# Moving one batch's token chain from the expert stage into the second attention of the next pass

## The chip, the cores and the metric

The kernel runs on 1 core of one Trainium2 chip. The metric is the device time of one execution in microseconds: the median of 3 runs of the kernel before is 898.42 us (895.74, 898.42 and 900.06). The profile is of one further execution, which took 900.84 us; its span, from the first to the last instruction, is 899.1 us.

## The reference

The input is x (4 batches, 64 channels, 128 time steps, 64 variables) and txt (4, 32, 64). Each batch is computed alone, through one layer:

```python
# 1 tokens: 8 patches of 16 steps, stride 8, real FFT, one projection -> 512 image tokens + 32 text tokens
h = tok(x, W);  h = concatenate([h, txt], axis=1)                    # (4, 544, 64)
# 2 first attention ("1"): one head of 64, relative bias, no mask
a = layernorm(layernorm(h));  q, k, v = split(a @ qkv_w + qkv_b)
o = (softmax(q k^T + rel_bias) * scale) v @ proj_w + proj_b
h = h + layernorm(o)
# 3 second attention ("2") on x2 = layernorm(h): 4 heads of 16, 2 key heads, rotary, causal mask
a = rmsnorm(x2);  x3 = x2 + softmax(mask(q k^T / 4)) v @ wo.T
# 4 experts: 8 experts of 170 hidden, best two by the router
f = rmsnorm(x3);  p = softmax(f @ router_w.T);  w = top2(p) / sum(top2(p))
y = x3 + sum_e w_e * (silu(f @ w1_e.T) * (f @ w3_e.T)) @ w2_e.T
out = h + y
```

## The kernel before

544 tokens make nine tiles (eight of 128, one of 32). Weights stay on the chip. The work of a batch is four pieces, each a list of steps; a step has a part on several engines, and every engine walks the same list and takes its own part of each step, in order. So the list (the plan) is the order of every engine's queue.

- **Token chain** of a batch: `tok` 0 to 2 (fp32 projection on TensorE from xs and xpad, lines 534, 845, 1232), `tokT` (transpose into h0, lines 544 and 840), `ln1a`, `ln1b`, `ln1c` (two layer norms in one: VectorE, a square on ScalarE, a gain and an inverse root on GpSimd, lines 1143 to 1151, 863, 1068, 1003), `turn1`, `qkv1` 0 to 4, `split1`, `stack1` 0 to 5 (operands of attention 1 in two bf16 halves, transposed into qt, qm, kt1, kt2; lines 554, 567, 1263, 873 to 877, 576, 883 and 889). In the lists of numbers it is TOK_X (`tok`), TOK_HEAD and TOK_TAIL.
- **Attention 1** of a batch (S1, T1, E1, V1, X1, O1 for each tile), then X_END (`ln2a` to `ln3c`) and HEADS (`ystart` to `stack2`), which make the operands of attention 2.
- **Attention 2** of a batch (S2, T2, E2, V2, X2, O2), then Y_MID (its projection, a norm, the router).
- **Experts** of a batch (`up` and `down`), with the output.

The program is five passes, with a barrier of all engines behind each: FIRST (weights, token chain of batch 0); START (attention 1 and X_END and HEADS of batch 0, token chain of batch 1); FULL, a hardware loop of two turns b = 0, 1 (attention 2 and experts of batch b; attention 1, X_END and HEADS of batch b+1; token chain of batch b+2); LAST1 (the same with b = 2 and no token chain); END (attention 2 and experts of batch 3).

In FULL and LAST1 the two attentions are interleaved (A12) with attention 1 five tiles late, so that the first 104 steps are attention 2 alone. The helper `place` puts side lists between the steps of a main list, at positions written out by hand. TOK_AT puts the three `tok` steps behind the last O2, among the rest of attention 1; NEXT_AT puts `tokT` to `stack1` among the `up` and `down` steps; X_AT puts X_END and HEADS there; in START, START_AT mixes the whole token chain with X_END and HEADS.

An S2 step is one matmul into one of two score banks (line 671, with a mask matmul of line 674 on the diagonal), whose maximum VectorE takes (line 1299) before the bank is free again. An E2 step is a few matmuls into one of two other banks (line 692), which ScalarE turns into exponentials (line 922). The steps of JOBS (all transposes and projections, T2 among them) take turns in banks 6 and 7, and each waits until the one two before has been read. At the start of a pass with a token chain SyncE loads the batch's x into xs (line 374, two transfers of 1024 KB in the profile's count) and the last time step into xpad (line 376); the text (line 447) waits in FULL and START until h0 has been used (s_h1).

## Time and profile before

| | us |
|---|---|
| runs (3) | 895.74 / 898.42 / 900.06 |
| the profiled execution | 900.84 |
| its span | 899.1 |
| mean granted TensorE clock | 0.866 of full |

| engine | busy us | share of the span | instructions |
|---|---|---|---|
| TensorE matmul | 677.9 | 75% | 6975 |
| VectorE | 515.6 | 57% | 1240 |
| ScalarE | 350.6 | 39% | 823 |
| GpSimd | 137.4 | 15% | 251 |

A share is a mean over five passes of different make-up. In the rows further down, PE is TensorE's matmul, PEld its weight load, DVE VectorE, ACT ScalarE, POOL GpSimd, SP SyncE. PEclk is the granted clock, where 1.00 is 2.4 GHz and 0.50 is 1.2 GHz. An fp32 matmul of the program is two records.

### The profile page before, as it was taken

To read this page: it belongs to the slowest core of one execution; us is meant where nothing else is said; L and a number is where in the kernel's file an instruction comes from. 1 tells how busy PE (TensorE), PEld (TensorE's weight loads), DVE (VectorE), ACT (ScalarE), POOL (GpSimd) and SP (SyncE) were. 2 spreads that over 40 slices of the span, in tenths; PEclk is the share of its full clock that TensorE was granted. 3 is DMA by queue.
4 is the path that set the end of the run, shared out by engine and by line. 5 is a ranking of instruction groups with operands and counts; after the bars stand their busy time and mean duration, and the time that the engine had idled before them with its cause. 6 is when DMAs were issued, how large, how long until landed. Compare 5 with 4: busy or idle time off the path is not lost. (4 is left out here: it accounts for less than half of the span.)

```text
span 899.1 us, 17762 instructions
## 1 busy us (share of the span) xinstructions
PE 677.9 (75%) x6975; PEld 473.8 (53%) x6991; DVE 515.6 (57%) x1240; ACT 350.6 (39%) x823; POOL 137.4 (15%) x251
## 2 busy tenths in 40 slices
PE   6647972587997588587997688687997587875596
PEld 6325641345665376345665377445665375453276
DVE  0553435475544768475544768665545877753566
ACT  0223323535633345345532434345643351454331
POOL 4130025000103231000112231000113310001100
PEclk9957995579999889879997788869997899798699
DMA  9405000050000000320000000000000000000000
GB/s 174 85 0 96 2 1 1 3 94 1 2 1 1 1 1 1 66 45 1 2 1 1 1 1 1 13 2 2 1 3 1 1 1 13 1 1 2 1 1 13
DMA packets 23848, 14.40 MB, mean 16 GB/s; under 512 B 14426, under 2 KB 23642, under 8 KB 23770
## 3 DMA queue, kind: packets, MB, share of 16 engines
q1 hardware_dynamic: 16426, 10.86, 6.6%
q10 hardware_dynamic: 7344, 2.42, 1.7%
q8 instruction: 59, 0.97, 0.5%
q14 instruction: 19, 0.16, 0.1%
HBM read 12.19 MB, written 1.09 MB: 15 GB/s over the span
## 5 line engine op out<-in xcount | busy, mean ns | idle before, releaser
L1299 DVE TENSOR_REDUCE pmax<-bank 128x1 f32<-128x512 f32 (+14 forms) x288 | 152.4, 537 | 121.7 <-PE bank L674 56.4
L922 ACT ACTIVATE pt<-bank 128x512 f32<-128x512 f32 (+4 forms) x328 | 141.2, 462 | 114.8 <-PE bank L640 39.5
L746 PE MATMUL bank<-ht_m,wt_hi 128*128 128x384 bf16 (+3 forms) x264 | 90.4, 349 | 38.4 <-DVE hid L1461 38.1
L764 PE MATMUL bank<-w2s,hid 128*128 128x128 f32 (+4 forms) x792 | 107.0, 280 | 4.5 <-DVE hid L1461 4.4
L764 PEld LDWEIGHTS bank<-w2s,hid 128*128 128x128 f32 (+2 forms) x792 | 102.6, 192 | 11.0 <-DVE hid L1461 5.9
L963 ACT ACTIVATE silu<-bank 128x384 f32<-128x384 f32 (+2 forms) x132 | 60.8, 463 | 113.7 <-PE bank L747 112.9
L671 PE MATMUL bank<-fk,fq 128*32 128x352 bf16 (+6 forms) x232 | 87.5, 382 | 22.6 <-PEq L1492 10.5
L1461 DVE TENSOR_TENSOR hid<-bank,silu 128x384 f32<-128x384 f32 (+2 forms) x132 | 67.1, 520 | 45.7 <-ACT silu L963 44.7
L747 PE MATMUL bank<-ht_m,wt_lo 128*128 128x384 bf16 (+3 forms) x264 | 89.3, 345 | 0.0
L692 PE MATMUL bank<-fqm,fk 128*128 128x128 bf16 (+1 forms) x720 | 69.8, 214 | 21.3 <-ACT pt L922 19.2
L692 PEld LDWEIGHTS bank<-fqm,fk 128*128 128x128 bf16 x720 | 44.4, 99 | 57.9 <-issue 47.0
L634 PE MATMUL bank<-qt,kt 128*128 128x128 bf16 (+1 forms) x324 | 62.5, 224 | 14.5 <-ACT qm L928 11.8
L746 PEld LDWEIGHTS bank<-ht_m,wt_hi 128*128 128x128 bf16 (+1 forms) x264 | 29.7, 112 | 62.2 <-DVE hid L1461 49.2
L1308 DVE CUSTOM_DVE_ANT_0 bank<-bank,relq 128x384 f32<-128x384 f32 (+6 forms) x60 | 33.3, 555 | 50.3 <-PE bank L611 49.9
L635 PE MATMUL bank<-qm,kt 128*128 128x128 bf16 (+1 forms) x324 | 62.0, 222 | 0.0
L1041 POOL TENSOR_SCALAR fqb<-rmax 128x4 bf16<-128x4 f32 (+1 forms) x36 | 8.7, 241 | 325.7 <-DVE rmax L1328 325.7
L650 PE MATMUL bank<-pt,v 128*64 128x128 f32 (+3 forms) x648 | 56.5, 283 | 0.5 <-ACT pt L922 0.5
L708 PE MATMUL bank<-pt,vf 128*32 128x128 f32 (+2 forms) x1440 | 46.6, 265 | 8.4 <-ACT pt L922 8.0
L634 PEld LDWEIGHTS bank<-qt,kt 128*128 128x128 bf16 x324 | 33.7, 104 | 28.8 <-ACT qm L928 16.7
L671 PEld LDWEIGHTS bank<-fk,fq 128*128 128x128 bf16 (+1 forms) x240 | 24.0, 101 | 44.1 <-issue 25.6
L650 PEld LDWEIGHTS bank<-pt,v 128*64 128x64 f32 (+1 forms) x648 | 37.2, 141 | 16.6 <-issue 11.0
L708 PEld LDWEIGHTS bank<-pt,vf 128*32 128x32 f32 (+1 forms) x1440 | 33.6, 113 | 15.7 <-issue 13.4
(241 smaller groups left out, 1246.9 us busy)
## 6 DMA issues: line engine op xcount, KB each, us to landing
xs<-in_x SPq DMA_DIRECT2D x8, 1024.0 KB, 11.0
hid<-in_w ACTq DMA_DIRECT2D x4, 320.0 KB
out_dram<-res SPq DMA_DIRECT2D x4, 192.0 KB, 2.3
pt<-bias_ext SPq DMA_DIRECT2D x1, 576.0 KB, 7.4
pt<-in_w ACTq DMA_DIRECT2D x1, 340.0 KB, 12.5
hid<-in_tok_w SPq DMA_DIRECT2D x1, 288.0 KB
out_dram<-res SPq DMA_DIRECT2D x4, 64.0 KB, 1.7
const<-in_const ACTq DMA_DIRECT2D x1, 244.5 KB, 3.1
```

Source lines behind the costliest of these rows:

```text
L634: nc.tensor.matmul(o, kt1[:, P * j:P * j + kw], qt[:, q0:q0 + w], start=True, stop=False)
L635: last = nc.tensor.matmul(o, kt2[:, P * j:P * j + kw], qm[:, q0:q0 + w], start=False, stop=(j > i))
L650: last = nc.tensor.matmul(bank[5][r0:r0 + C, 0:w], v1[0:kw, j, :], pt[0:kw, g % PT_RING, w * jj:w * jj + w], start=(j < 2), stop=(j >= NT ...
L671: last = nc.tensor.matmul(dst[0:w, 0:k1 - k0], fq[:, h // 2, q0:q0 + w], fk[:, h % 2, k0:k1], start=True, stop=not diag)
L692: last = nc.tensor.matmul(o, fk[:, h % 2, P * j:P * j + kw], fqm[:, h // 2, q0:q0 + w], start=True, stop=(j < i))
L708: last = nc.tensor.matmul(bank[4][32 * h:32 * h + 32, 0:w], vf[0:kw, j, h % 2, :], pt[0:kw, g % PT_RING, w * jj:w * jj + w], start=(j == 0 ...
L746: nc.tensor.matmul(dst, wt(wt_hi, first + c, r), ht_m[:, a:z], start=True, stop=False)
L747: last = nc.tensor.matmul(dst, wt(wt_lo, first + c, r), ht_m[:, a:z], start=False, stop=True)
L764: last = nc.tensor.matmul(dst[0:w, C * e0:C * (e0 + ne)], hid[0:r, t % 2, c, q0:q0 + w], w2s[0:r, C * blk:C * (blk + ne)], start=(c == 0), ...
L922: nc.scalar.activation(pt[0:kw, g % PT_RING, 0:m * w], bank[2 + g % 2][0:kw, 0:m * w], ACT.Exp, scale=scale_).then_inc(s_exp, 1)
L1299: nc.vector.tensor_reduce(parts[:, n:n + 1], bank[g % 2][0:w, 0:cols[1] - cols[0]], AX.X, ALU.max).then_inc(s_red, 1)
L1461: nc.vector.tensor_tensor(hid[0:r, t % 2, c, 0:z - a], bank[2 * pair(n) + 1][0:r, 0:z - a], silu[0:r, n % 3, 0:z - a], ALU.mult).then_inc( ...
```

## The change

The token chain of batch b+1 is taken from the pass before and put into the pass in which attention 1 of that batch runs: its 13 steps stand, by the new TOK_AT, between the first 90 steps of attention 2 of batch b. START has no token chain any more. The loop keeps its two turns; the pass behind it, LAST1, becomes a FULL pass with a token chain (batch 3). x is loaded one pass ahead: in START at its start (batch 1), in a FULL pass once `tok` 2 has been done on xs (batch b+2), on a semaphore of its own (s_xnext), ahead of the output's transfers on SP. The waits on h0 and on the end of attention 1 go, since the chain's buffers are free at a pass's start; the clearing of two rows of qm (line 1275) is now announced to TensorE (s_clear). X_AT, the positions of X_END and HEADS among the expert steps, is set wider.

```diff
--- before.py
+++ after.py
@@ -200,18 +200,14 @@
 LAST_A2 = A12.index([("O2", A2_TILES[-1])]) + 1
 
 MID_AT = [2, 6, 14, 18, 24, 30, 36]
-TOK_AT = [0, 16, 30]
-X_AT = [0, 3, 6, 8, 10, 13, 14, 16, 18, 20, 23, 26, 29]
-NEXT_AT = [19, 21, 25, 28, 30, 32, 32, 35, 39, 43]
+TOK_AT = [4, 12, 20, 30, 34, 40, 46, 54, 60, 66, 74, 82, 90]
+X_AT = [0, 3, 6, 9, 12, 14, 17, 20, 23, 26, 29, 32, 36]
 WEIGHTS_AT = [0, 2, 3, 4, 4, 5, 6, 8, 9, 10]
-START_AT = [0, 2, 5, 7, 9, 10, 12, 13, 13, 13, 13, 13, 13]
-A12_END = A12[:LAST_A2] + place(A12[LAST_A2:], (Y_MID, MID_AT))
-A12_TOK = A12[:LAST_A2] + place(A12[LAST_A2:], (Y_MID, MID_AT), (TOK_X, TOK_AT))
+ATTENTION = place(A12[:LAST_A2], (TOK_X + TOK_HEAD + TOK_TAIL, TOK_AT)) + place(A12[LAST_A2:], (Y_MID, MID_AT))
 
 ORDER_FIRST = [[("fold", 0)]] + TOK_X + place(TOK_HEAD + TOK_TAIL, (WEIGHTS, WEIGHTS_AT))
-ORDER_START = A1 + place(X_END + HEADS, (TOK_X + TOK_HEAD + TOK_TAIL, START_AT))
-ORDER_FULL = A12_TOK + place(MOE + MOE_END, (X_END + HEADS, X_AT), (TOK_HEAD + TOK_TAIL, NEXT_AT))
-ORDER_LAST1 = A12_END + place(MOE + MOE_END, (X_END + HEADS, X_AT))
+ORDER_START = A1 + X_END + HEADS
+ORDER_FULL = ATTENTION + place(MOE + MOE_END, (X_END + HEADS, X_AT))
 ORDER_END = A2 + Y_MID + MOE + MOE_END
 
 
@@ -390,7 +386,7 @@
             return {W_QKV2: P, W_WO: C, W_ROUTER: NE}.get(k) or rows_of((k - W_ONE) % NC)
 
 
-        s_txt, s_xload = sem("s_txt"), sem("s_xload")
+        s_txt, s_xload, s_xnext, s_clear = sem("s_txt"), sem("s_xload"), sem("s_xnext"), sem("s_clear")
         s_dve, s_pool = sem("s_dve"), sem("s_pool")
         s_job = sem("s_job")
         s_taken = [sem("s_taken0"), sem("s_taken1")]
@@ -417,7 +413,7 @@
         def chunk_cols(t):
             return t * CW, min((t + 1) * CW, TOK)
 
-        def run_pass(plan, by, b_tok):
+        def run_pass(plan, by, b_tok, b_load):
 
 
             has_tok, has_y, has_end = "tok" in plan.names, "up" in plan.names, "ln2a" in plan.names
@@ -439,10 +435,8 @@
                         sp.dma_start(dft[:, :], A["dft"]).then_inc(s_w, 16)
                         sp.dma_start(w_raw[:, :, :], wv).then_inc(s_w, 16)
                     if has_tok:
-                        load_x(sp, b_tok, s_xload)
-                        if has_end:
-                            sp.wait_ge(s_h1, 1)
                         if is_first:
+                            load_x(sp, b_tok, s_xload)
                             sp.wait_ge(s_zero, 1)
                         sp.dma_start(h0[0:TXT, FULL, :], A["txt"][b_tok]).then_inc(s_txt, 16)
                     if is_first:
@@ -461,6 +455,11 @@
 
                         sp.wait_ge(s_ext, 48)
                         sp.dma_start(rel[:, :], bass.AP(ext.tensor, 0, [[1, P], [1, BIAS_W]])).then_inc(s_rel, 16)
+                    if b_load is not None:
+                        if has_tok:
+                            sp.wait_ge(s_job, plan.job["tok", 2] + 1)
+                        load_x(sp, b_load, s_xnext)
+                        sp.wait_ge(s_xnext, 64)
                     if has_y:
                         sp.wait_ge(s_res, 6)
                         sp.dma_start(out[by][0:6 * P, :].rearrange("(i p) c -> p i c", p=P), res[:, 0:6, :]).then_inc(s_out, 16)
@@ -523,10 +522,9 @@
 
 
                     def tok(g):
-                        if g == 0:
+                        if g == 0 and is_first:
                             pe.wait_ge(s_xload, 64)
-                            if is_first:
-                                pe.wait_ge(s_tokc, 1)
+                            pe.wait_ge(s_tokc, 1)
                         o, _ = job("tok", g)
                         for q in range(HALF):
                             dst = o[:, :].rearrange("p (u v) -> p u v", v=V) if g < 2 else o[:, 0:V]
@@ -603,6 +601,7 @@
 
                     def S1(i, n):
                         if i == n == 0 and plan.before("stack1", "S1"):
+                            pe.wait_ge(s_clear, 1)
                             for k in range(6):
                                 taken(pe, "stack1", k)
                         w, q0, (k0, k1) = tokens(i), P * i, a1_s(i)[n]
@@ -835,8 +834,6 @@
 
                     def tokT(_):
                         o, _, s = job("tokT", 0)
-                        if has_end:
-                            act.wait_ge(s_h1, 1)
                         nc.scalar.copy(h0[:, 0:FULL, :], o[:, :].rearrange("p (i c) -> p i c", c=C)).then_inc(s, 1)
 
                     def tok(g):
@@ -1242,8 +1239,6 @@
                         if is_first:
                             dve.wait_ge(s_zero, 1)
                             dve.wait_ge(s_par, 16 * 9)
-                        if has_end:
-                            dve.wait_ge(s_xl, 1)
                         center(h0)
 
                     def ln1b(_):
@@ -1270,9 +1265,8 @@
 
                     def stack1(k):
 
-                        if k == 0 and "E1" in plan.names:
-                            dve.wait_ge(s_st, plan.exps)
-                            nc.vector.memset(qm[C:C + 2, :], 0.0)
+                        if k == 0 and not is_first:
+                            nc.vector.memset(qm[C:C + 2, :], 0.0).then_inc(s_clear, 1)
 
                     def split2(_):
                         dve.wait_ge(s_fqk_hi, 1)
@@ -1492,12 +1486,12 @@
             nc.all_engine_barrier()
 
 
-        run_pass(Plan(ORDER_FIRST), None, 0)
-        run_pass(Plan(ORDER_START), None, 1)
+        run_pass(Plan(ORDER_FIRST), None, 0, None)
+        run_pass(Plan(ORDER_START), None, None, 1)
         with nc.Fori(0, B - 2) as b:
-            run_pass(Plan(ORDER_FULL), b, b + 2)
-        run_pass(Plan(ORDER_LAST1), B - 2, None)
-        run_pass(Plan(ORDER_END), B - 1, None)
+            run_pass(Plan(ORDER_FULL), b, b + 1, b + 2)
+        run_pass(Plan(ORDER_FULL), B - 2, B - 1, None)
+        run_pass(Plan(ORDER_END), B - 1, None, None)
 
 
 def constants():
```

How the queues stand now. The line numbers of the changed kernel are a few lower: L670, L532, L681 and L1293 answer to L671, L534, L682 and L1299.

TensorE, first steps of a FULL pass (pmax's score matmuls fk,fq; mask matmuls; the transposes of T2 fqb), before:

```order
L671 MATMUL bank0<-fk,fq 32x352
L671 MATMUL bank1<-fk,fq 32x352
L671 MATMUL bank0<-fk,fq 32x352
L674 MATMUL bank0<-mask_s,identb 32x32
L671 MATMUL bank1<-fk,fq 32x352
L671 MATMUL bank0<-fk,fq 32x352
L671 MATMUL bank1<-fk,fq 32x352
L674 MATMUL bank1<-mask_s,identb 32x32
```

The same place now:

```order
L670 MATMUL bank0<-fk,fq 32x352
L670 MATMUL bank1<-fk,fq 32x352
L670 MATMUL bank0<-fk,fq 32x352
L673 MATMUL bank0<-mask_s,identb 32x32
L670 MATMUL bank1<-fk,fq 32x352
L532 MATMUL bank6<-xs,w_tok 128x512 x4
L670 MATMUL bank0<-fk,fq 32x352
L670 MATMUL bank1<-fk,fq 32x352
L673 MATMUL bank1<-mask_s,identb 32x32
```

The first quarter of the token projection (four fp32 matmuls of 512 columns) now stands behind the fourth score matmul; the second stands behind the twelfth, ahead of the first T2.

VectorE in the same pass now, from its start (pmax are the score maxima, h_feat the sum of the projection's halves):

```order
L1293 TENSOR_REDUCE pmax<-bank0 32x1
L1293 TENSOR_REDUCE pmax<-bank1 32x1
L1293 TENSOR_REDUCE pmax<-bank0 32x1
L1293 TENSOR_REDUCE pmax<-bank1 32x1
L1229 TENSOR_TENSOR h_feat<-bank6,h_feat 64x64x7
L1293 TENSOR_REDUCE pmax<-bank0 32x1
L1293 TENSOR_REDUCE pmax<-bank1 32x1
```

Before, twelve maxima stood there without a break; now the fifth waits behind the sum of h_feat.

VectorE in the first third of the experts (hid is the product that frees a pair of banks, gate_m the router's arithmetic, stat_x and sq the norm `ln3b`), before:

```order
L1461 TENSOR_TENSOR hid<-bank1,silu 128x384
L1150 TENSOR_REDUCE stat_x<-sq 128x9
L1151 TENSOR_SCALAR stat_x<-stat_x 128x9
L1375 TENSOR_SCALAR stat_x<-stat_x 128x9
L1376 RECIPROCAL stat_x<-stat_x 128x9
L1377 TENSOR_TENSOR stat_x<-stat_x 128x9
L1378 TENSOR_SCALAR stat_x<-stat_x 128x9
L1379 TENSOR_TENSOR stat_x<-stat_x 128x9
L1461 TENSOR_TENSOR hid<-bank3,silu 80x384
L1438 TENSOR_TENSOR gate_m<-gate_m,gate_e 128x72
```

The same place now:

```order
L1455 TENSOR_TENSOR hid<-bank1,silu 128x384
L1455 TENSOR_TENSOR hid<-bank3,silu 80x384
L1432 TENSOR_TENSOR gate_m<-gate_m,gate_e 128x72
L1433 TENSOR_TENSOR gate_s<-gate_s 128x9
L1434 TENSOR_SCALAR gate_s<-gate_s 128x9
L1435 RECIPROCAL gate_s<-gate_s 128x9
L1436 TENSOR_TENSOR gate_w<-gate_m,gate_s 128x72
L1455 TENSOR_TENSOR hid<-bank3,silu 128x384
L1147 TENSOR_REDUCE stat_x<-sq 128x9
```

The norm's seven instructions no longer stand between the last two products of the first third, but behind the first product of the second third.

## Rows read from the trace of the kernel before

**Rows 1.** Windows, by pass; after the busy times: granted clock, DMA share, GB/s.
```profile
73.60:178.00 104.40, 68.20 (x634) 46.27 (x637) 45.98 (x117) 36.09 (x83) 21.52 (x31) 0.75 0.12 22
178.00:378.80 200.80, 157.39 (x1715) 109.90 (x1720) 124.52 (x296) 86.68 (x200) 29.61 (x52) 0.92 0.08 16
378.80:581.20 202.40, 164.19 (x1715) 115.05 (x1720) 124.77 (x296) 84.67 (x198) 29.61 (x52) 0.88 0.06 10
581.20:760.60 179.40, 144.96 (x1628) 102.16 (x1632) 114.61 (x276) 75.00 (x179) 26.39 (x50) 0.90 0.01 3
```

**Rows 2.** Windows, LAST1: to the last O2, to the first up, experts.
```profile
581.20:662.80 81.60, 71.39 (x953) 45.46 (x956) 48.65 (x127) 39.51 (x99) 6.44 (x29) 0.89 0.01 2
662.80:692.50 29.70, 23.04 (x295) 17.19 (x292) 14.17 (x40) 11.14 (x29) 7.96 (x12) 0.87 0.01 2
692.50:760.60 68.10, 50.53 (x385) 39.51 (x384) 51.79 (x110) 24.35 (x52) 11.98 (x9) 0.93 0.02 5
```

**Rows 3.** Windows, the last two stages of FULL b = 0, then of b = 1.
```profile
257.60:295.90 38.30, 30.97 (x330) 21.42 (x330) 15.67 (x42) 12.27 (x31) 7.98 (x12) 0.91 0.00 1
295.90:378.80 82.90, 56.91 (x448) 43.97 (x448) 60.58 (x127) 35.05 (x71) 15.18 (x11) 0.91 0.05 11
458.40:499.10 40.70, 33.70 (x330) 23.41 (x330) 15.74 (x43) 12.32 (x31) 7.97 (x13) 0.85 0.00 1
499.10:581.20 82.10, 60.93 (x448) 47.16 (x448) 60.75 (x127) 34.00 (x70) 15.18 (x11) 0.85 0.02 4
```

**Rows 4.** Timeline of START: start, us, instruction [idle before].
```profile
122.17 0.33 DVE L1320 TENSOR_SCALAR qkv<-bank,rec,scale 32x63 f32<-32x63 f32 x1
...
127.15 0.58 ACT L845 COPY h_feat<-bank 64x512 f32<-64x512 f32 x1 [5.66 <-PE bank L534]
127.84 0.63 DVE L1232 TENSOR_TENSOR h_feat<-bank,h_feat 64x448 f32<-64x448 f32 x1 [5.34 <-ACT h_feat L845]
128.38 0.73 DVE L1353 TENSOR_TENSOR qkv<-qkv,par 128x567 f32<-128x567 f32 x1
...
152.02 1.39 POOL L1068 TENSOR_TENSOR hn<-xc,par 128x576 f32<-128x576 f32 x1
152.17 2.17 DVE L1393 TENSOR_TENSOR rope<-rope 128x864 f32<-128x864 f32 x1 [2.09 <-POOL rope L1098]
...
161.65 1.28 DVE L1291 COPY fk<-bank 64x640 bf16<-64x640 bf16 x3
...
175.59 1.09 ACT L883 COPY kt<-bank 66x640 bf16<-66x640 bf16 x2 [0.35 <-PE bank L576]
```

**Rows 5.** Timeline of the loop's back edge.
```profile
374.78 1.28 ACT L933 ACT_TABLE_LOAD   x1 [4.60 <-PEq L1492]
378.78 0.77 PE L671 MATMUL bank<-fk,fq 128*32 128x352 bf16 x2 [8.58 <-issue]
```

**Rows 6.** Windows, attention 2 alone, split where the clock rises (b = 0, LAST1).
```profile
178.00:190.00 12.00, 9.41 (x51) 3.37 (x53) 8.82 (x17) 2.38 (x6) 0.45 (x2) 0.51 0.99 176
190.00:219.50 29.50, 24.72 (x427) 16.22 (x424) 18.90 (x41) 16.38 (x39) 1.83 (x8) 1.00 0.02 3
581.20:599.50 18.30, 15.70 (x154) 6.77 (x156) 13.38 (x25) 4.22 (x12) 0.92 (x4) 0.50 0.01 1
599.50:624.80 25.30, 20.41 (x321) 13.61 (x321) 14.75 (x34) 14.71 (x33) 1.38 (x6) 1.00 0.01 2
```

**Rows 7.** Timeline, TensorE: tok 0 and 1 in FIRST and in START.
```profile
24.42 9.59 PE L534 MATMUL bank<-xs,w_tok 128*128 128x512 f32 x16 [2.19 <-DVE w_tok L1167]
121.86 8.68 PE L534 MATMUL bank<-xs,w_tok 128*128 128x512 f32 x16
130.38 1.00 PE L534 MATMUL bank<-xpad,w_tok 128*128 128x64 f32 x8
```

**Rows 8.** Windows, START, tok from its first record.
```profile
121.86:124.60 2.74, 2.74 (x5) 1.19 (x5) 0.48 (x2) 0.00 (x0) 0.00 (x0) 0.50 0.03 6
124.60:131.00 6.40, 6.40 (x21) 3.22 (x19) 2.35 (x5) 1.44 (x3) 0.81 (x1) 0.97 0.00 0
```

**Rows 9.** Timeline of LAST1's experts.
```profile
706.06 1.40 POOL L1068 TENSOR_TENSOR hn<-xc,par 128x576 f32<-128x576 f32 x1 [5.98 <-DVE xc L1145]
706.62 0.93 DVE L1419 TENSOR_TENSOR gate_w<-gate_p,gate_s 128x72 f32<-128x72 f32 x1
711.67 0.50 PE L746 MATMUL bank<-ht_m,wt_hi 128*128 128x384 bf16 x1 [6.45 <-DVE hid L1461]
711.96 0.53 PE L747 MATMUL bank<-ht_m,wt_lo 128*128 128x384 bf16 x1
716.33 0.33 PE L747 MATMUL bank<-ht_m,wt_lo 128*128 128x384 bf16 x1
```

**Rows 10.** One line: its forms and times (ns).
```profile
L1393 DVE TENSOR_TENSOR rope<-rope x4: 1057/1058/2165, 152.2 to 730.2; 128x864 f32<-128x864 f32 x4
```

**Rows 11.** DMA issues: KB each, us from issue to landing.
```profile
xs<-in_x SPq DMA_DIRECT2D x8, 1024.0 KB, 11.0
```

## The prediction

> **What bounds the kernel now.** I read the windows by pass first, because the change moves one kind of work from pass to pass. From first matmul to first matmul START takes 104.4 us, the two FULL passes 200.8 and 202.4, LAST1 179.4 [rows 1]. LAST1 is FULL without a token chain, so a chain costs 21.4 and 23.0 us there. The busy times of the two kinds of pass differ by 12.4 us on PE, 9.9 on DVE, 11.7 on ACT and 3.2 on POOL (157.39 against 144.96, and so on): that is the chain's work. In price it is nearly the sum of two engines, so little of it lies beside other work.
>
> Then the stages. LAST1's experts hold PE for 50.5 of 68.1 us and DVE for 51.8: neither is full, each waits for the other [rows 2]. The `tok` steps lengthen the stage ahead of the experts from 29.7 to 38.3 and 40.7 us with 7.9 us more of PE; the rest of the chain lengthens the experts from 68.1 to 82.9 and 82.1 [rows 2, 3]. Of the 82.9, 4.0 is the loop's back edge: ACT starts its next pass at 374.78, PE at 378.78, its idle time put down to issue [rows 5]. So the chain's rest costs 82.9 - 4.0 - 68.1 = 10.8 us and 14.0 us there, mean 12.4.
>
> Where the chain goes, attention 2 alone, PE is busy 24.7 of 29.5 us at full clock, DVE 18.9, ACT 16.4 [rows 6]: PE at 84%, in a chain of short alternations with DVE (score, maximum) and ACT (scores, exponentials). The first 12.0 us of b = 0 and the first 18.3 us of LAST1 run at 1.2 GHz.
>
> **What goes.** In both kernels there are three chains behind FIRST: in START, FULL, FULL before, and in FULL, FULL, FULL after. So the question is the price of a chain in each place. The two FULL passes fall back to LAST1's 179.4: 21.4 + 23.0 = 44.4 us, of which the back edge's 4.0 stays, since there still is one: 40.4.
>
> START: the last O1 ends at 122.50 and the stage now runs to 178.00, 55.5 us. `ln2a` starts late, at 128.38, since DVE first waits for the `tok` projection. From there the trace's own chain of X_END and HEADS ends with the last copy of fk at 161.65 + 1.28 = 162.93: 34.6 us [rows 4]. (The merged row holds three of four copies.) In it I take out 1.1 us, as one DVE rope instruction took 2.17 beside the token chain's gain on POOL, against 1.06 elsewhere [rows 4, 10], and 0.4 for smaller intrusions: 33.1. Behind the last copy comes the barrier: 175.59 + 1.09 = 176.68 to 178.00, 1.3 us. START then ends at 122.5 + 0.1 + 33.1 + 1.3 = 157.0, 21.0 us earlier. Bounds: 18 (the chain has further waits of its own) and 23.
>
> The rows bear out the Trainium skill's page "SBUF — State Buffer", section "SBUF: two separate sides": a DVE instruction with two SBUF inputs and a POOL instruction that reads SBUF exclude each other for a whole instruction. One more place is L1419's 0.93 us beside the same POOL gain [rows 9]. By that rule the moved gain wouldn't hold the score maxima, whose input is in PSUM, but the chain's own two-input DVE instructions could hold POOL's max_row ahead of T2, by 0.8 us each time they meet. The sum puts nothing for it.
>
> Removed in all: 40.4 + 21.0 = 61.4 us. Each of the three new chains may cost 61.4 / 3 = 20.5 us before the change loses.
>
> **What comes, per pass.** First `tok`. Its first sixteen records took 9.59 us from a low clock in FIRST and 8.68 in START, the last eight 1.00 [rows 7]. At a pass's start the clock is at 1.2 GHz [rows 6], so 9.6 + 0.9 = 10.5 us of solid PE. Behind each of the first two, the next maximum waits for ACT's copy (0.58) and DVE's sum (0.63) of h_feat [rows 4], while only two score banks are left to PE: 1 us each. That is 12.5. Against it stands the clock: in START it rose 2.7 us into this work [rows 8], in FIRST, with 0.9 us more for the same sixteen records, later still; I take 4.4. `tok` 0 would start some 2.6 us into the pass (an estimate: four score steps at 0.65 us, as DVE's maxima are 0.52 us each, 8.82 for 17, plus waits), so the rise would come near 7 us instead of 18.3 in LAST1. What an earlier rise is worth, the trace shows: it came at 12.0 us in b = 0 and at 18.3 in LAST1, and the stretch took 41.5 against 43.6 us (12.0 + 29.5, 18.3 + 25.3) [rows 6], 0.33 us for each us. So 11.3 us earlier gives 3.7 back. Net 8.8. Bounds: 5 (PE's work at full clock, 7.9, partly in idle time) and 16 (both blocks at the low clock and no gain).
>
> The rise in START came within solid `tok` work, at 2.7 us [rows 8]; that in b = 0 and LAST1 came after 12.0 and 18.3 us of broken-up scores [rows 6]. The Trainium skill's page "TensorE: Matmul & The Clock Gate", section "What's actually happening", has the throttled clock as the default and activity as what releases it; the trace agrees. By it the gain holds in all three passes; without it the sum would be 3 x 3.7 = 11 us higher.
>
> The chain's rest, from b = 0's experts against LAST1's: 6.4 us of PE (56.9 - 50.5), DVE 8.8 (60.6 - 51.8), ACT 10.7 (35.1 - 24.4) [rows 2, 3]. In the experts it cost 12.4, with DVE at 76% before it came. In attention DVE is at 64% and ACT at 56% [rows 6], PE is fuller. In one place DVE stands still within a step: `ln1c` (two products, ACT's cast, a difference). I take 8, between 3 (half of PE's own work in its idle time, all else hidden) and 14 (the dearer of the two places in the experts). The five copies of `split1` and the eight of `stack1` hold ACT in bursts; the exponentials queue behind them, and E2 and V2 on PE behind those.
>
> The wider X_AT: in LAST1 PE stood 6.45 us until a hid product at 711.67, and its next matmuls took 0.53 us, against 0.33 later [rows 9]. The queue in front held `ln3b`'s seven DVE instructions, about 2 us. They now come one product later, behind the first-third's last. That takes up to 2 us from the stall and, if the clock doesn't fall, some 1.6 more (eight matmuls at 0.2). Bounds 3.6 gained and 1 lost (nothing gained, `stack2` ending later among the `down` steps); I take 2 gained.
>
> No cost: the load of x. It takes 11 us [rows 11], starts behind `tok` 2, and on SP only the output's transfers queue behind its wait, over 100 us later. TensorE no longer waits for it. s_clear is set by a memset some ten steps ahead of its use. If the load were late, nothing would wait before the next pass.
>
> Sum per pass: 8.8 + 8 - 2 = 14.8, times three 44.4. Change: 44.4 - 61.4 = -17.0. Against the profiled execution's own 900.84 us that is 883.8. This execution lies 2.4 us above the median of the runs, 898.42; I go half that way: 883.
>
> **Rivals.**
> 1. The chain hides well: token work fills PE's idle time and the other engines', `tok` 5.5 (near its lower bound), the rest 5, X_AT -2: 8.5 x 3 = 25.5, so 900.8 - 35.9 = 865. For it: DVE and ACT are idle a third of this stretch and more. Against: each queue is in order, and `tok` comes in solid blocks.
> 2. The same price wherever it stands: the mean of what FULL paid, (17.4 + 23.0) / 2 = 20.2, with no gain from X_AT: 60.6 against 61.4, so 900. For it: PE is as full there as in the experts. Against: part of the old price was the first third of the experts, where DVE was already late.
> 3. Slower: attention 2's alternation of scores and maxima is broken at `tok` 0 and 1 and then by every DVE and ACT block, and the clock rises no earlier. `tok` 12.5, the rest 12.4 as in the experts, X_AT nothing: 24.9 x 3 = 74.7, 13.3 us slower: 914. It decides once a pass pays more than 20.5. For it: two score banks only, PE idle only 16%. Against: the rise in START 2.7 us into `tok`, and DVE's 36% of idle time.
>
> **Chances.** Forecast (872 to 894) 0.56, rival 1 0.17, rival 2 0.13, rival 3 0.14. About 0.5% (4.5 us) is what a measurement of this kernel tells from no change, so below 893.9 is faster and above 902.9 slower. Forecast and rival 1 are faster, with a quarter of rival 2 at most: 0.76. The same: the rest of rival 2, 0.11. Slower: 0.13. The range takes in rival 1 and rival 2: 864 to 902, with rival 3 left out.
>
> **What would show it.** START near 83 us, from 104. Three FULL passes of about 194 each (179.4 + 14.8), the first with the back edge's 4 us more. The clock at 1.00 some 7 us into each FULL pass; if it stays at 0.50 beyond 12, the 3.7 is wrong. From a pass's start to the first S1 matmul 43.6 + 16.8 = 60 us; much above is rival 3, near 54 rival 1. In the experts no PE wait over 5 us for hid and 66 us in place of 68; if it is still 6.45, the X_AT term is wrong. The forecast as a whole is wrong if the three passes take over 200 us each.

## The result, and the profile after

| | us |
|---|---|
| before, median of 4 runs | 899.2 (895.74 to 900.06) |
| after, median of 4 runs | 915.05 (911.57 to 917.77) |
| ratio after / before | 1.018, interval 1.0135 to 1.0228 |
| the profiled execution of after, its span | 916.26, 914.5 |
| mean granted TensorE clock, before and after | 0.866, 0.862 |

The changed kernel is 1.8% slower. The forecast was 883 us, 17 us faster; the prediction was wrong, in its sign and by 32 us. 915 lies beside the time of rival 3 (914), which had been given a chance of 0.14.

From the page of the profile after, busy time and instructions of each engine:

```profile
PE 689.6 (75%) x6991; PEld 484.5 (53%) x6991; DVE 511.4 (56%) x1240; ACT 350.2 (38%) x823; POOL 135.9 (15%) x251
```

The instructions are those of before (1240, 823 and 251; the 16 matmul records more are within what a trace misses). VectorE is busy for 4 us less, TensorE for 12 us more with the same matmuls, which speaks for more of them at the low clock. So the question is where the passes stand still or run slowly.

The windows of after, by pass, with the columns of [rows 1]; then the last pass of the FULL kind by the stages of [rows 2]; then the stretch of the first such pass in which attention 2 and the token chain run, split where the granted clock changes, as in [rows 6]:

```profile
74.90:158.30 83.40, 49.71 (x550) 35.42 (x551) 34.11 (x97) 25.27 (x63) 17.84 (x29) 0.75 0.15 27
158.30:365.50 207.20, 165.05 (x1719) 115.68 (x1720) 123.89 (x296) 86.84 (x200) 29.26 (x52) 0.89 0.07 13
365.50:573.60 208.10, 166.35 (x1719) 116.39 (x1719) 123.89 (x296) 84.39 (x198) 29.25 (x52) 0.88 0.07 13
573.60:777.90 204.30, 164.70 (x1718) 115.52 (x1719) 123.76 (x296) 85.67 (x199) 29.27 (x52) 0.90 0.01 3
...
573.60:679.70 106.10, 88.51 (x1043) 57.05 (x1044) 58.04 (x147) 50.08 (x120) 9.82 (x32) 0.90 0.01 2
679.70:709.10 29.40, 22.83 (x292) 16.93 (x290) 13.99 (x39) 11.02 (x29) 7.84 (x12) 0.91 0.01 2
709.10:777.90 68.80, 53.37 (x385) 41.54 (x385) 51.73 (x110) 24.57 (x52) 11.61 (x9) 0.89 0.02 5
...
158.30:164.60 6.30, 5.99 (x10) 2.23 (x11) 1.89 (x4) 1.16 (x1) 0.00 (x0) 0.50 0.01 3
164.60:191.90 27.30, 20.41 (x216) 11.09 (x214) 18.53 (x37) 8.93 (x22) 4.14 (x6) 1.00 0.44 79
191.90:198.70 6.80, 5.77 (x76) 4.13 (x76) 3.10 (x6) 2.06 (x5) 0.46 (x2) 0.50 0.01 3
198.70:212.30 13.60, 9.23 (x134) 6.51 (x134) 8.79 (x20) 8.33 (x20) 0.46 (x2) 1.00 0.01 1
212.30:219.10 6.80, 5.59 (x45) 4.50 (x45) 2.44 (x7) 5.70 (x13) 0.00 (x0) 0.50 0.01 2
219.10:224.90 5.80, 5.22 (x84) 3.34 (x83) 2.73 (x5) 3.18 (x9) 0.46 (x2) 0.99 0.01 3
```

Read it from the top. START is 83.4 us long, where the forecast had 83.4. The three passes of the FULL kind take 207.2, 208.1 and 204.3 us, where the forecast had 194 (and 198 for the first). The last of them and LAST1 of [rows 2] differ by the token chain and X_AT alone: the first stage, up to the last O2, grew from 81.6 to 106.1 us, the middle one went from 29.7 to 29.4, the experts from 68.1 to 68.8. So nearly the whole loss lies ahead of the last O2. It can be placed closer. From the pass's first matmul to its first S1 before and after took 43.7 us (LAST1) and 68.0 us, and from there to the first `up` 67.7 and 67.6. All of the 24.3 us lies in attention 2 alone, the stretch that holds the token chain.

Inside that stretch the last six windows show what the forecast did not have. The clock rises at 6.3 us, as forecast (7), and then falls twice, for 6.8 us each time. Together 19.9 us of the stretch run at 1.2 GHz; in LAST1 it was 18.3 in one piece. The stretch takes 66.6, 71.4 and 68.0 us in the three passes, with 19.9, 27.7 and 20.5 us of it at 1.2 GHz.

The second pass is the longest for a reason of its own. TensorE stands 3.70 us between two matmuls of one group, and the profile shows nothing that it waits for ("issue"). The row of the window, and the matmul behind it:

```profile
392.20:395.90 3.70, 0.01 (x1) 0.00 (x0) 1.72 (x4) 0.54 (x1) 1.40 (x1) 1.00 1.14 199
```

```profile
395.91 0.27 PE L691 MATMUL bank<-fqm,fk 128*128 128x128 bf16 x2 [3.70 <-issue]
```

The load of the next x runs then, at 199 GB/s. In the profiles of after and of the runs below that have the chain (or `tok`) in attention 2, ten in all, such a stop of 3.1 to 4.2 us falls into the load in 8 of the 20 passes that load x, and into none of the 10 third passes, which load nothing. (Nor does one fall into the loads of START, or into those of the kernel before, which lie at a pass's start.) A stretch with it is 2.6 to 4.9 us longer than the others of its kernel. No run moves the load or leaves it out, so that the load makes the stop is likely and not shown.

The account: before, the three passes that now hold a chain (two FULL, LAST1) took 582.6 us; now 619.6, 37.0 more. START gives back 21.0, END 1.9, FIRST takes 1.3 more. The sum is 15.4, as the spans differ by 914.5 - 899.1 = 15.4.

Where the clock falls, the timeline of after (start, us, instruction, in brackets the idle time before it and what ended it):

```profile
168.03 0.75 PE L670 MATMUL bank<-fk,fq 128*32 128x352 bf16 x2 [1.43 <-DVE pmax L1293]
...
188.09 1.82 POOL L1000 TENSOR_TENSOR stat_x<-stat_x,const 128x9 f32<-128x9 f32 x1 [0.81 <-DVE stat_x L1247]
189.61 0.22 PE L694 MATMUL bank<-mask_t,identb 128*128 128x128 bf16 x1
189.95 0.76 DVE L1234 TENSOR_TENSOR hn<-hn,stat_x 128x576 f32<-128x576 f32 x1 [0.56 <-POOL stat_x L1000]
190.75 0.76 DVE L1252 TENSOR_TENSOR hn<-hn,par 128x576 f32<-128x576 f32 x1
191.54 0.67 ACT L849 CAST hl_x<-hn 128x576 bf16<-128x576 f32 x1 [2.53 <-DVE hn L1252]
192.11 1.08 ACT L919 ACTIVATE pt<-bank 128x512 f32<-128x512 f32 x2
192.24 0.76 DVE L1153 TENSOR_TENSOR hl_x<-hn,hl_x 128x576 bf16<-128x576 f32 x1 [0.74 <-ACT hl_x L849]
192.85 1.94 PE L707 MATMUL bank<-pt,vf 128*32 128x128 f32 x32 [3.02 <-ACT pt L919]
...
206.13 1.08 PE L707 MATMUL bank<-pt,vf 128*32 128x128 f32 x32 [0.40 <-ACT pt L919]
208.47 0.68 ACT L870 CAST ql<-qkv 128x576 bf16<-128x576 f32 x1
...
210.71 0.24 ACT L874 COPY v<-qkv 32x63 f32<-32x63 f32 x1
210.85 0.36 ACT L930 COPY fqm<-bank 128x256 bf16<-128x256 bf16 x1
211.26 0.51 PE L691 MATMUL bank<-fqm,fk 128*128 128x128 bf16 x6 [2.17 <-ACT fqm L930]
```

Two places, one mechanism.

**`ln1c`.** ScalarE's part of the step is one cast (L849) of what VectorE has multiplied twice (L1234, L1252), and VectorE in turn stood at the step's head for GpSimd's root (L1000). By the written order the cast comes ahead of a tile's exponentials (L919). ScalarE stands 2.53 us for it and then takes the exponentials, so V2 (L707) comes 3.02 us late on TensorE. The clock is at 1.2 GHz from 191.9 on, and V2's 32 records take 1.94 us, against 1.08 at 206.13.

**`split1`.** Five ScalarE copies in a row (L870 to L874, 208.47 to 210.95; the three in the middle are left out here) stand ahead of the copy of fqm (L930) that T2 and the next E2 need. TensorE waits 2.17 us, and from 212.3 the clock is low again.

The Trainium skill's page "TensorE: Matmul & The Clock Gate", section "Architectural detail: the array is 16× 32×32, not 1× 128×128", says that ScalarE's and VectorE's queues are strictly first in, first out. The trace agrees: the last matmul of the scores (L694) is done at 189.83, ScalarE has nothing to do, and still the exponentials start only at 192.11, behind the cast. TensorE's 3.02 us, from 189.83 to 192.85, are that delay and the first of the exponentials.

### The profile page after: what moved, and what is told of

Same layout as the page of the kernel before. It is cut to its first block and busy times, and to the rows that moved or that the text cites. A ratio compares the mean times of both kernels' runs of the same rounds, so it can differ in the third digit from the quotient of the medians.

```text
span 914.5 us, 17790 instructions
## 1 busy us (share of the span) xinstructions
PE 689.6 (75%) x6991; PEld 484.5 (53%) x6991; DVE 511.4 (56%) x1240; ACT 350.2 (38%) x823; POOL 135.9 (15%) x251
## 5 line engine op out<-in xcount | busy, mean ns | idle before, releaser
L1293 DVE TENSOR_REDUCE pmax<-bank 128x1 f32<-128x512 f32 (+14 forms) x288 | 150.1, 537 | 124.0 <-PE bank L673 62.4
L919 ACT ACTIVATE pt<-bank 128x512 f32<-128x512 f32 (+4 forms) x328 | 141.5, 462 | 118.9 <-PE bank L639 34.1
L745 PE MATMUL bank<-ht_m,wt_hi 128*128 128x384 bf16 (+3 forms) x264 | 92.6, 357 | 32.7 <-DVE hid L1455 32.6
L670 PE MATMUL bank<-fk,fq 128*32 128x352 bf16 (+6 forms) x240 | 85.9, 363 | 32.4 <-DVE pmax L1293 11.8
L691 PE MATMUL bank<-fqm,fk 128*128 128x128 bf16 (+1 forms) x720 | 72.3, 220 | 26.4 <-ACT pt L919 14.2
L746 PE MATMUL bank<-ht_m,wt_lo 128*128 128x384 bf16 (+3 forms) x264 | 91.5, 353 | 0.0
L691 PEld LDWEIGHTS bank<-fqm,fk 128*128 128x128 bf16 x720 | 46.9, 101 | 58.0 <-issue 37.8
L707 PE MATMUL bank<-pt,vf 128*32 128x128 f32 (+2 forms) x1440 | 52.6, 286 | 14.9 <-ACT pt L919 14.8
L634 PE MATMUL bank<-qm,kt 128*128 128x128 bf16 (+1 forms) x324 | 61.4, 220 | 0.0
L649 PE MATMUL bank<-pt,v 128*64 128x128 f32 (+3 forms) x648 | 56.3, 281 | 0.7 <-ACT pt L919 0.7
L670 PEld LDWEIGHTS bank<-fk,fq 128*128 128x128 bf16 (+1 forms) x240 | 23.7, 101 | 55.5 <-issue 29.3
L707 PEld LDWEIGHTS bank<-pt,vf 128*32 128x32 f32 (+1 forms) x1440 | 37.7, 120 | 23.5 <-issue 18.9
L633 PEld LDWEIGHTS bank<-qt,kt 128*128 128x128 bf16 x324 | 33.2, 103 | 27.7 <-ACT qm L925 15.5
## 6 DMA issues: line engine op xcount, KB each, us to landing
pt<-in_w ACTq DMA_DIRECT2D x1, 340.0 KB, 12.4
```

Source lines behind the costliest of these rows:

```text
L633: nc.tensor.matmul(o, kt1[:, P * j:P * j + kw], qt[:, q0:q0 + w], start=True, stop=False)
L634: last = nc.tensor.matmul(o, kt2[:, P * j:P * j + kw], qm[:, q0:q0 + w], start=False, stop=(j > i))
L649: last = nc.tensor.matmul(bank[5][r0:r0 + C, 0:w], v1[0:kw, j, :], pt[0:kw, g % PT_RING, w * jj:w * jj + w], start=(j < 2), stop=(j >= NT ...
L670: last = nc.tensor.matmul(dst[0:w, 0:k1 - k0], fq[:, h // 2, q0:q0 + w], fk[:, h % 2, k0:k1], start=True, stop=not diag)
L691: last = nc.tensor.matmul(o, fk[:, h % 2, P * j:P * j + kw], fqm[:, h // 2, q0:q0 + w], start=True, stop=(j < i))
L707: last = nc.tensor.matmul(bank[4][32 * h:32 * h + 32, 0:w], vf[0:kw, j, h % 2, :], pt[0:kw, g % PT_RING, w * jj:w * jj + w], start=(j == 0 ...
```

## The experiments

The theory after the result: the loss is made by ScalarE's (and VectorE's) blocks of the chain that stand ahead of score work, through the gaps that they leave on TensorE and through the clock that falls behind each gap. Its rivals: the wider X_AT makes the loss; the `tok` blocks cost far more than 8.8 us; the chain's rest simply costs that much wherever it stands and however it is cut; the low clock at the passes' starts is to blame.

The runs were made in three groups, each on one chip with its own runs of the kernel before (medians 898.47, 897.74 and 898.59). Each ratio is to the kernel before of its own group, and variants of different groups are compared by these ratios.

**1. The old X_AT.** Everything else as in after.

```diff
-X_AT = [0, 3, 6, 9, 12, 14, 17, 20, 23, 26, 29, 32, 36]
+X_AT = [0, 3, 6, 8, 10, 13, 14, 16, 18, 20, 23, 26, 29]
```

> The changed kernel with the old positions X_AT of X_END and HEADS among the expert steps, all else as changed. Theory A (the wider positions only move a stall: PE's wait for hid fell from 6.45 to 3.2-3.8 us and a new one of 2.4 us came at up's last third): within 3 us of the changed kernel, 912 to 918. Rival (the wider positions did gain 2 us a pass, hidden by something else): about 921. Rival (they cost the 1 us a pass by which the expert stage is longer than LAST1's): about 912, PE's wait at 6.45 us again.

Measured: 917.31 us, ratio 1.021 (1.0181 to 1.0239). With the new X_AT it was 1.018 (1.0135 to 1.0228), so no difference that the intervals part. From the first `up` to the next pass it took 73.9, 69.8 and 69.5 us in the three passes, with the new one 73.3, 69.1 and 68.8: 0.6 to 0.7 us each, in one execution of either, in the last two passes at the same granted clock of 0.89. TensorE's wait for hid was 6.45 us again. X_AT didn't cause the loss, and by these stages it gives a third of the 2 us forecast for it.

**2. TensorE kept busy across the two gaps.** Twelve and nine idle matmuls of 512 columns, into a bank that nothing reads, ahead of the places where TensorE waits behind `ln1c` and `split1`.

```diff
+WARM, WARM_AT = [[("warm", n)] for n in (12, 9)], [50, 78]
...
+                    def warm(n):
+                        for _ in range(n):
+                            nc.tensor.matmul(bank[5][:, :], identb[:, :], rel_hi[:, 0:512], start=True, stop=True)
```

> The changed kernel with 12 and 9 matmuls of 512 columns without use, into a bank free at that time, in the two places where PE stands 3.0 and 2.2 us in each attention (ahead of V2 of the second tile, ahead of E2 of the fourth). Theory A (the two stalls of the chain also make the clock fall for 6.8 us each, and that is a part of the price): the clock stays at 1.00 from 7 us on, the stretch to the first S1 shrinks by 3 to 4 us a pass, 903 to 907. Theory B (the chain's work is the price, the clock beside the point): no change, or up to 1 us a pass slower, 915 to 918.

Measured: 902.16 us, ratio 1.0052 (1.0018 to 1.0086), about 12 us below after and 0.8 us below theory A's range. The windows of the same stretch, split where the clock changes:

```profile
157.60:164.70 7.10, 6.75 (x11) 2.62 (x12) 1.89 (x4) 1.22 (x1) 0.00 (x0) 0.50 0.01 2
164.70:212.50 47.80, 38.25 (x464) 22.90 (x463) 31.16 (x64) 21.80 (x50) 5.04 (x10) 1.00 0.25 46
212.50:215.90 3.40, 3.40 (x30) 2.55 (x27) 1.69 (x5) 2.91 (x7) 0.00 (x0) 0.50 0.00 0
215.90:221.80 5.90, 5.21 (x84) 3.40 (x83) 2.73 (x5) 3.32 (x9) 0.45 (x2) 1.00 0.00 0
```

In this first pass the fall at `ln1c` is gone and the one at `split1` is half as long; the stretch takes 64.2 us, from 66.6, and in the other two 68.4 and 64.2, from 71.4 and 68.0. (In the second a fall of 3.4 us stays, behind the stop of its load.) TensorE did 21 matmuls more per pass and the kernel became faster. So the low clock that these matmuls take away costs about 4 us per pass by the medians, 2.4 to 3.8 by the stretches, near a quarter of what the chain's rest costs in run 4. ScalarE's wait at `ln1c` is still there, 2.52 us; it is the next run's subject.

**3. The chain in single steps.** ScalarE's cast and VectorE's difference of `ln1c` become steps of their own (`ln1d`, `ln1e`), placed later than the products; `split1` becomes four steps, and each `qkv1` and `stack1` is placed by itself. 25 steps in place of 13, the same instructions.

```diff
-TOK_HEAD = [[("tokT", 0)], [("ln1a", 0)], [("ln1b", 0)], [("ln1c", 0)]]
-TOK_TAIL = [[("turn1", 0)], [("qkv1", k) for k in range(3)], [("qkv1", 3), ("qkv1", 4)], [("split1", 0)],
+TOK_HEAD = [[("tokT", 0)], [("ln1a", 0)], [("ln1b", 0)], [("ln1c", 0), ("ln1d", 0), ("ln1e", 0)]]
+TOK_TAIL = [[("turn1", 0)], [("qkv1", k) for k in range(3)], [("qkv1", 3), ("qkv1", 4)], [("split1", k) for k in range(4)],
...
-TOK_AT = [4, 12, 20, 30, 34, 40, 46, 54, 60, 66, 74, 82, 90]
+TOK_AT = [4, 12, 20, 29, 33, 38, 45, 49, 51, 54, 58, 60, 62, 64, 66, 69, 71, 73, 77, 79, 82, 85, 88, 92, 96]
+TOK_FINE = [[e] for step in TOK_X + TOK_HEAD + TOK_TAIL for e in step]
...
```

> The changed kernel with the chain cut finer inside attention 2: ScalarE's cast of ln1c and VectorE's difference as steps of their own, four and two steps later; the five copies of split1 in four steps; each qkv1 and stack1 a step. The same instructions. Theory A (in-order stalls: ScalarE is held by the chain, exponentials queue behind it, PE idles 3.0 + 2.2 us and loses its clock twice): PE's gaps over 1 us in the stretch gone but for tok's, clock held, 6 to 8 us a pass less, 891 to 897. Theory B (the work of the chain on three engines is the price): within 2 us a pass, 909 to 921.

Measured: 886.17 us, ratio 0.988 (0.9851 to 0.9908): faster than the kernel before by 1.2%, and than after by some 3%. The gain is larger than theory A had it. Its first such pass, in windows split at the clock, and then TensorE's timeline at the two V2 that answer to 192.85 and 206.13 of after:

```profile
157.10:162.60 5.50, 5.17 (x9) 1.94 (x10) 1.89 (x4) 1.20 (x1) 0.00 (x0) 0.50 0.01 3
162.60:169.40 6.80, 4.69 (x17) 1.64 (x16) 3.97 (x9) 0.58 (x1) 0.00 (x0) 1.00 0.00 0
169.40:172.90 3.50, 3.50 (x5) 1.43 (x6) 0.63 (x2) 0.00 (x0) 0.44 (x2) 0.51 0.00 0
172.90:215.90 43.00, 35.46 (x532) 23.89 (x532) 30.55 (x64) 27.22 (x63) 5.49 (x10) 1.00 0.29 51
```

```profile
191.67 1.08 PE L708 MATMUL bank<-pt,vf 128*32 128x128 f32 x32 [1.31 <-DVE qkv_y L1340]
201.57 1.08 PE L708 MATMUL bank<-pt,vf 128*32 128x128 f32 x32 [0.31 <-ACT pt L925]
```

From 172.90 to the end the clock stays up, both V2 take 1.08 us, and the wait ahead of the first is 1.31 us, from 3.02. The first S1 comes at 58.8, 58.2 and 57.9 us, from 66.6, 71.4 and 68.0. By the medians the same work in the same stretch costs 9.5 us less per pass when `ln1c` and `split1` no longer stand there as blocks; in the first and third passes, which have no stop in either kernel, the stretch is 7.8 and 10.0 us shorter. The theory says so, and the rival "it costs that much however it is cut" is excluded.

**4. Without the rest of the chain.** The FULL passes keep `tok` 0 to 2 and leave out everything of the chain from `tokT` to `stack1`, and the load of the text rows; the clearing of qm's two rows stands behind `tok` 2. So batches 1 to 3 compute on old operands.

```diff
-ATTENTION = place(A12[:LAST_A2], (TOK_X + TOK_HEAD + TOK_TAIL, TOK_AT)) + place(A12[LAST_A2:], (Y_MID, MID_AT))
+ATTENTION = place(A12[:LAST_A2], (TOK_X, TOK_AT[:3])) + place(A12[LAST_A2:], (Y_MID, MID_AT))
...
```

> The FULL passes keep the three tok steps but leave out the token chain's rest (tokT to stack1) and the text's load, so batches 1 to 3 compute on old operands. Splits the 25 us that a chain costs in attention 2. Theory A (tok near its worked-out 8.8 us with the clock's gain, the rest 16, twice the 8 of the forecast): 3 x 16 less than the changed kernel, about 867, first S1 43.6 + 9 = 53 us into a pass. Rival (tok's blocks are the dear part, 16 or more, at the low clock): 888 or more, first S1 at 60 us.

Measured: 864.41 us, ratio 0.962 (0.9578 to 0.9662). Against after that is (914.8 - 864.4) / 3 = 16.8 us per pass for the chain's rest (914.8 is 1.0182 times this group's 898.47). The stretch itself is 15.5, 16.0 and 16.6 us shorter. The windows from the pass's start to the first S1, in the second and the third pass:

```profile
347.79:403.16 55.37, 44.31 (x499) 25.29 (x500) 29.54 (x62) 19.34 (x47) 2.27 (x10) 0.90 0.22 40
538.94:590.27 51.33, 42.89 (x498) 24.12 (x499) 29.35 (x62) 20.02 (x47) 2.29 (x10) 0.93 0.01 1
```

`tok` alone makes it 51.3 us in the third pass and 51.1 in the first, from LAST1's 43.7: 7.7 and 7.4, with the earlier rise of the clock in it. In the second pass, where TensorE stood 3.14 us within the load of x and the clock fell behind it (31.2 to 34.6 us in), it was 55.4, 11.7 more. The forecast's 8.8 for `tok` lies between, and is the mean of the three, 8.9. So `tok` isn't what was mis-sized: the rest is, 16.8 against 8. And against this run the chain's rest in single steps costs (886.2 - 864.4) / 3 = 7.3 us per pass.

**5. and 6. One cut at a time.** In the first only `ln1c` is cut into its three steps (positions 45, 49, 51); in the second only `split1`, `qkv1` and `stack1` are placed singly.

```diff
+TOK_AT = [4, 12, 20, 29, 33, 38, 45, 49, 51, 54, 60, 66, 74, 82, 90]
...
+TOK_AT = [4, 12, 20, 30, 34, 40, 46, 54, 58, 60, 62, 64, 66, 69, 71, 73, 77, 79, 82, 85, 88, 92, 96]
...
```

> The changed kernel with ln1c alone cut (products, ScalarE's cast, VectorE's difference as three steps, and tokT to ln1c placed as in the kernel fine); split1, qkv1 and stack1 as in the changed kernel. The chain cut finer in all places took 28.9 us off. Theory A (two stalls of the same kind, each with a clock fall): this takes about half, 899 to 905, the first low stretch at 34 us into a pass gone, the second at 54 still there. Rival (split1 and stack1 are nearly all of it): 910 or more.

> The other half: split1, qkv1 and stack1 cut and placed as in the kernel fine, ln1c left as in the changed kernel. Theory A: 897 to 903, the low stretch at 54 us gone and the one at 34 us still there; the two halves together add up to the 28.9 us, or to less if one stall prepares the other. Rival (ln1c is nearly all of it): 910 or more.

Measured: `ln1c` alone 904.76 us, ratio 1.0063 (1.0029 to 1.0097), about 11 us below after; `split1` and its neighbours alone 894.08, ratio 0.9958 (0.9926 to 0.9989), about 20 us below. (The first lies in its theory's range, the second 3 us below it.) The sum, 31, is near the 27 of both together (1.0182 - 0.988 of 898), so the two places are nearly independent, as far as intervals of 3 us and more can tell. The clock goes with them, in all three passes: with `ln1c` cut the low stretch some 34 us into the pass is gone and the one from 52 on stays, with `split1` and its neighbours cut the other way round. The second run cuts three things at once: in after a wait of 1.0 to 1.4 us for a copy of `stack1` follows that of 2.17 us for `split1`, and both are gone. How its 20 us divide between `split1`, `qkv1` and `stack1` was not tested.

**7. The same cut where the chain was before.** The kernel before, its chain from `tokT` on in the experts, in the same single steps.

```diff
-NEXT_AT = [19, 21, 25, 28, 30, 32, 32, 35, 39, 43]
+NEXT_AT = [19, 21, 25, 28, 29, 30, 31, 32, 32, 32, 33, 33, 35, 36, 36, 37, 38, 39, 40, 41, 42, 43]
...
```

> The kernel before with the token chain cut in the same way among the expert steps of its FULL passes (START left as it is). Asks whether the finer cut or the place gives the 12 us by which the fine kernel beats the kernel before. Theory A (in the experts VectorE is the engine that runs late, ScalarE has room, so ScalarE's bursts matter little there): within 3 us of before, 895 to 901. Rival (cut finely, the chain is as cheap in either place): two passes at 5 us less each, about 888.

Measured: 907.35 us, ratio 1.0101 (1.0041 to 1.016): slower than uncut, where the theory had no change. From the first `up` to the next pass it took 86.8 and 82.9 us, from 82.9 and 82.1 [rows 3]. Another 3.0 us lie at the starts of these two passes, where this execution's clock rose at 17.8 and 18.0 us, from 11.8 and 12.4. One new wait there is seen in its timeline, TensorE's transposes for VectorE's late difference:

```profile
563.34 0.80 PE L554 MATMUL bank<-identb,hl_x 128*128 128x128 bf16 x8 [1.96 <-DVE hl_x L1161]
```

In the kernel before no wait of this kind stands at that step. So the cut isn't a gain in itself. A likely account, not tested: in the experts no attention exponentials wait behind ScalarE's block, so there was little to win, and VectorE's half, placed by itself and later, came late to a chain that ran close behind it. These positions were chosen once and not tuned, so this shows that the cut doesn't help everywhere and not that it can't help there. On the question how much of run 3's gain needs the new place, it says only this: cut in the old place 1.0101, cut in the new one 0.988.

**8. and 9. The clock at the passes' ends.** Fourteen idle matmuls of 512 columns behind TensorE's last step of each FULL pass, in the kernel of run 3 and in the kernel before (there at the end of LAST1 too), to carry a high clock into the next pass.

```diff
+                    if has_y and has_end:
+                        for _ in range(14):
+                            nc.tensor.matmul(bank[0][:, :], identb[:, :], rel_hi[:, 0:512], start=True, stop=True)
```

> The kernel fine with 14 matmuls of 512 columns without use behind TensorE's last step of each FULL pass, in the 4 us in which it stands at the barrier. Asks what the low clock at a pass's start is worth now: 4.4 to 7.4 us of it in fine, after FULL passes. Theory (0.33 us for each us of an earlier rise, as read from the kernel before): two FULL passes at 2 us less, and END, whose rise came 15 us in, 4 to 5 less: 877 to 880. Rival (the start is bound by the alternation with VectorE and the clock is worth nothing there, or the clock falls in spite of it): 884 to 888.

> The kernel before with 14 matmuls of 512 columns without use behind TensorE's last step of each pass that has experts, but for the last pass. Measures the forecast's rate by itself, that each us by which the clock rises earlier at a pass's start is worth 0.33 us: three passes start after such a pass, with 12 to 18 us at the low clock before. Theory (the rate holds and the clock stays up): 3 x 4 to 6 us less, 880 to 887. Rival (the start is bound by the alternation of scores and maxima): 895 to 900, though the clock is up from the start or soon after.

Measured: 885.45 us, ratio 0.9824 (0.9755 to 0.9893), beside 0.988 (0.9851 to 0.9908) without: the intervals overlap, inconclusive. And 897.82, ratio 0.9992 (0.9966 to 1.0018): no change. Both lie where the rivals had them. The start of LAST1 in the latter:

```profile
577.30:580.00 2.70, 1.85 (x8) 0.62 (x8) 2.28 (x5) 0.00 (x0) 0.00 (x0) 1.00 0.00 0
580.00:593.70 13.70, 11.90 (x139) 5.17 (x140) 10.08 (x19) 3.85 (x11) 0.92 (x4) 0.50 0.01 2
593.70:620.10 26.40, 21.50 (x331) 14.18 (x330) 15.68 (x36) 15.12 (x34) 1.38 (x6) 1.00 0.01 2
```

The clock was up at the start and fell after 2.7 us, in the middle of the scores, for 13.7 us; END went the same way (3.4 us up, then low to 13.6). At the loop's second turn, where TensorE stood 4.95 us ahead of the pass in spite of the idle matmuls, the clock was low from the start to 16.4 us. So where the clock is carried over the barrier, it falls again within the scores, and the idle end of the pass before is not all that makes a pass start slowly. LAST1's first S1 comes at 42.8 us, from 43.7. In the kernel of run 3 the first E2 comes at 17.5 to 18.6 us with or without the idle matmuls (8.7 in LAST1): what holds it, by the theory of the next run, is the two `tok` blocks of 5.4 us ahead of it.

**10. `tok` in quarters too.** Run 3, and `tok` 0 and 1, the two large blocks of the projection (eight records each), cut in four steps each of one matmul (two records), placed between the scores.

```diff
-TOK_AT = [4, 12, 20, 29, 33, 38, 45, ...
+TOK_AT = [1, 3, 5, 7, 9, 11, 14, 16, 20, 29, 33, 38, 45, ...
+TOK_FINE = [[e] for g in range(2) for e in [("tokq", g, 0), ("tokq", g, 1), ("tokq", g, 2), ("tok", g)]]
...
```

> The kernel fine with tok 0 and 1 also cut: their four fp32 matmuls each as four steps, one behind every second step of the first twenty (positions 1, 3, 5, 7 and 9, 11, 14, 16). The same work. Theory A (the solid blocks hold VectorE's maxima for 5 to 6 us and that time is lost; cut, a part of tok goes beside them): E2 starts 13 to 15 us into a pass instead of 17.5, 2 to 4 us a pass less, 874 to 880. Rival (at the low clock PE is the bound there, so its work adds whichever way it is cut; or the clock rises later as the block is broken): 884 to 890.

Measured: 880.34 us, ratio 0.9793 (0.9757 to 0.9829): the fastest of those that do all the work, 2.1% below the kernel before, 0.3 us above theory A's range. TensorE's timeline of the first FULL pass in run 3 (`tok` 0 and 1 whole) and here (two of the quarters, the second with the wait that is left):

```profile
159.12 5.42 PE L533 MATMUL bank<-xs,w_tok 128*128 128x512 f32 x8
169.26 5.40 PE L533 MATMUL bank<-xs,w_tok 128*128 128x512 f32 x8
```

```profile
157.38 2.08 PE L540 MATMUL bank<-xs,w_tok 128*128 128x512 f32 x2
166.96 1.12 PE L540 MATMUL bank<-xs,w_tok 128*128 128x512 f32 x2 [0.89 <-DVE h_feat L1241]
```

`tok` 1 as one block ran at 1.2 GHz for the most part (5.40 us; the second low window of run 3, from 169.40, lies on it), while a quarter at the full clock takes 1.12. The first E2 comes 2 to 3 us earlier (15.6, 15.5, 15.0 us, from 18.3, 17.6, 17.5). In the second pass the clock fell twice all the same (13.7 to 17.1 and 30.7 to 37.6 us in; a stop of 4.20 us within the load ends at 30.3), and its first S1 came at 61.4 us, against 56.8 and 56.3 in the others.

**11. Only another position for `split1`.** After, with the block uncut, three places later.

```diff
-TOK_AT = [4, 12, 20, 30, 34, 40, 46, 54, 60, 66, 74, 82, 90]
+TOK_AT = [4, 12, 20, 30, 34, 40, 46, 54, 60, 66, 77, 82, 90]
```

> The changed kernel with one number changed: split1 at position 77 instead of 74, so that ScalarE's copy for T2 comes ahead of its five copies, not behind. Nothing is cut. Theory A (the burst as such is what costs, wherever it stands: now the exponentials of E2 queue behind it, not T2's copy): PE idles some 2 us at that place still, 911 to 916. Rival (the loss is T2's copy queued behind the burst): the idle of 2.2 us and the low stretch at 54 us gone, 903 to 907.

Measured: 911.25 us, ratio 1.0157 (1.0109 to 1.0205), as theory A had it, not told apart from after. Its timeline:

```profile
211.28 0.37 ACT L930 COPY fqm<-bank 128x256 bf16<-128x256 bf16 x1
211.54 0.68 ACT L870 CAST ql<-qkv 128x576 bf16<-128x576 f32 x1
213.92 0.84 ACT L919 ACTIVATE pt<-bank 128x512 f32<-128x512 f32 x2
214.65 0.38 PE L691 MATMUL bank<-fqm,fk 128*128 128x128 bf16 x4 [2.19 <-ACT pt L919]
```

The copy of fqm now goes ahead of the block, and the exponentials stand behind it: TensorE's wait is 2.19 us, from 2.17. So it isn't the order of the block and the copy that costs: at either of these two positions a block of 2.5 us comes out as 2.2 us of TensorE. Other positions were not tested.

## Why the prediction was wrong

**START: right.** Forecast 21.0 us less, measured 21.0. The rope instruction that cost 2.17 us beside GpSimd's gain [rows 10] takes 1.06 in after, as the forecast took it, and X_END and HEADS take 33.0 us from `ln2a` to the last copy of fk, forecast 33.1.

**The FULL passes' old chains: right, as far as it can be read.** The 40.4 us were the difference from LAST1. From the first S1 to the first `up` after takes 67.6 us, LAST1 67.7; the rest of the pass behaves as LAST1 does but for 0.7 us in the experts. The back edge's 4.0 us stayed (73.3 against 69.1 us from the first `up` to the next pass, in the first two passes).

**`tok`: right in size, 8.8 forecast; by run 4 7.4, 11.7 and 7.7 in the three passes.** The early rise came as forecast, at 6.3 to 7.4 us. One wait behind `tok` 0 is 1.43 us at 168.03, forecast 1. (The sum has 0.9 us for the last eight records, whose row says 1.00; that is 0.1 us a pass.)

**The load of x: put at no cost.** The forecast asked only who waits for the data. In the second pass TensorE stood 3.70 us in the midst of the load, with nothing that the profile shows to wait for, and its stretch was 4 us longer than the mean of the other two. That is a quarter of the execution's 15.4 us, if the load is its cause, which no run shows.

**The chain's rest: the step that failed.** It was taken at 8 us between 3 and 14; run 4 puts it at 16.8, above its upper bound. The forecast had the right sentence ("the five copies of `split1` ... hold ACT in bursts; the exponentials queue behind them, and E2 and V2 on PE behind those") and gave it no price. The length of the block could be read in the trace of before, in the experts, from the first of the five copies to the end of the last, 2.5 us:

```profile
358.46 0.66 ACT L873 CAST ql<-qkv 128x576 bf16<-128x576 f32 x1
...
360.69 0.24 ACT L877 COPY v<-qkv 32x63 f32<-32x63 f32 x1
```

ScalarE and VectorE take turns with TensorE at every tile of attention 2, so that block became a wait of 2.2 us there, whatever the engine's share of idle time. Cutting the blocks (run 3) gives back 9.5 us per pass, and what is left, 7.3, is near the 8 that the forecast took for work that hides in idle time. The upper bound failed with it: 14 was the chain's price in the experts, another place with other work waiting behind it, and a price there bounds nothing here.

**The clock: credited once, and not debited.** The forecast paid 3.7 us for an earlier rise and took the clock as up from there on. It fell again at or behind each of the gaps of 2 to 3 us; the low time in the stretch of the first pass is 6.3 + 6.8 + 6.8 = 19.9 us, against LAST1's 18.3, and 27.7 in the second. The rate itself, 0.33 us for each us of low clock at the start, nearly holds: over the eight passes of before and of runs 7 and 9 that hold no chain in attention 2 and start low, the first S1 comes at 41.6 us with a rise at 11.8 and at 43.7 with one at 18.2, and the others lie between, 0.29 us for each us. Run 2 gives the price of the later falls: about 4 us per pass. It is part of the 9.5, not beside it: when the blocks were cut, gap and fall went together. The Trainium skill's page "TensorE: Matmul & The Clock Gate", section "What's actually happening", which the prediction cites, has two halves: activity releases the throttle, and the throttled clock is the default. The prediction used the first. The trace agrees with both: the clock rose at 164.6, within `tok`, and was down again at 191.9, within TensorE's gap of 3.02 us.

**X_AT: wrong in size.** Forecast 2 us less per pass, measured 0.6 to 0.7 by the stages of run 1. (The whole times, 917.3 and 914.8 us, have intervals too wide to exclude 2.) The experts did not reach the 66 us forecast: they grew from 68.1 to 68.8. The stall of 6.45 us [rows 9] did shrink, but another came behind it. The timeline of after, in the third pass's experts:

```profile
726.30 0.50 PE L745 MATMUL bank<-ht_m,wt_hi 128*128 128x384 bf16 x1 [3.80 <-DVE hid L1455]
...
755.46 0.42 PE L745 MATMUL bank<-ht_m,wt_hi 128*128 128x288 bf16 x1 [2.42 <-DVE hid L1455]
```

The granted clock of this stage was 0.89 against 0.93 in LAST1 [rows 2]. It need not be the change's doing: in the third passes of runs 2 to 6, 10 and 11, which run the same instructions there, it is 0.89 to 0.96, and the stage takes 68.6 to 67.0 us.

**Rival 3** had the mechanism, an alternation broken by blocks, and the total (24.9 us per pass; measured 24.9 in the third pass and 25.8 in the mean of the three). That the total fits is partly luck, as its split was another: it let `tok` cost 12.5 with no earlier rise and the rest 12.4; measured were 7.4 to 11.7 and 16.8. It was held at 0.14 because of the early rise, which did come, and "DVE's 36% of idle time", an average over a stretch, set against a queue's order at one place.

Still open: what makes TensorE stand still within the load of x, and why only in some passes. In runs 4 and 10 it is this stop, of 3.14 and 4.20 us, behind which the second pass lost its clock, while the third, with the same instructions for TensorE and no load, kept it.

## What to carry to other kernels

Work that is moved among an alternation of engines (scores, maximum, exponentials, product) pays for each long block that it puts ahead of the alternation on an in-order engine, beside what its work costs, and the engine's idle share doesn't show it: 2.5 us of ScalarE in one block cost 2.2 us of TensorE and a fall of its clock behind it. Place single instructions, and place the half of a step that waits for another engine some steps after the half that it waits for: here that turned 1.8% slower into 1.2% faster, and with the projection in quarters into 2.1%. A price read where the work stands now is no bound for the new place, where another consumer waits behind it. And a load that nobody waits for can still lie where it hurts: look for stops without a releaser in its time.

## What the runs showed of the hardware

- The clock fell in the midst of well-filled work: TensorE was busy 20.41 of the 27.30 us ahead of 191.9, and a gap of 3.02 us stood at that fall and one of 2.17 ahead of the fall at 212.3. Either fall lasted 6.8 us in the first pass; in the other two the low pieces at these places lasted 3.4 to 10.2 us.
- 21 useless matmuls in a pass made the kernel 1.3% faster (run 2), with the clock kept up across one gap and longer across the other; 14 before a pass did nothing for the time (run 9): the clock fell 2.7 us into the scores of LAST1, and at the loop's second turn it was low from the start.
- Passes of the same instructions can differ by 5 us: in run 10 the stretch took 56.8, 61.4 and 56.3 us, with one low piece of 4.3 us in the third pass and three pieces, 13.7 us in all, in the second. A single pass is no measure of a change of that size.
- TensorE stood 3.1 to 4.2 us with nothing shown to wait for in 8 of the 20 passes in which x was loaded beside attention 2, and in none of the 10 without a load; 3.70 us of it at 392.2 in after, at 199 GB/s.
